# Gated cross-attention and a mixture of experts on one core: work moved at the seams between stages

## The chip, the core and the metric

The kernel runs on one core of a Trainium2 chip. The engines are TensorE (PE, with its weight loads as PEld), VectorE (DVE), ScalarE (ACT), GpSimd (POOL) and SyncE (SP, which only issues DMAs here). They have queues of their own and meet through semaphores. The metric is the device time in microseconds (us) of one execution; less is better.

## What is computed

One block of a gated model over x of 8 x 512 tokens with 1024 features: layer norm, cross-attention with 32 heads in 8 groups, a tanh gate, then a second layer norm, RMS norm, a router that picks 4 of 32 experts per token, the experts and one shared expert, and a second gate.

```python
def _L0_xattn_ref(X, encoder_output, causal_mask, padding_mask, Wq, bq, Wk, bk, Wv, bv, Wo, bo):
    q = X @ Wq.T + bq
    k = encoder_output @ Wk.T + bk
    v = encoder_output @ Wv.T + bv
    ...
    scores = jnp.einsum('bgrqd,bgkd->bgrqk', q, k) / jnp.sqrt(jnp.float32(HD))
    scores = jnp.where(causal_mask[None, None, None, :, :], -jnp.inf, scores)
    scores = jnp.where(padding_mask[:, None, None, None, :], -jnp.inf, scores)
    w = jax.nn.softmax(scores, axis=-1)
    out = jnp.einsum('bgrqk,bgkd->bgrqd', w, v)
    ...
    return out @ Wo.T + bo
...
x = x + jnp.tanh(g_xattn[0]) * _L0_xattn_ref(_layernorm(x, axis=-1), ctx_2048, ...)
x = x + jnp.tanh(g_ffn[0]) * _L0_ffn_ref(_layernorm(x, axis=-1), ...)
```

## The kernel before

Everything is float32. A product of two float32 matrices is made in three passes (`three_passes`, lines 113 to 115): each operand is split into a high part (a copy to the reduced type float32r, made by ACT) and a low part (the rest, a subtraction, made by DVE in `low_part`, line 128, or for the output weights by POOL, line 564), and high x high, high x low and low x high are added up in PSUM.

The program is a row of stages. Each is a `nc.Block()`, at whose end all engines meet at a barrier; inside one, each engine runs the list written for it, in that order, and waits on semaphores by hand.

- `project_queries`. Tokens come in tiles of 128 rows, 4 tiles to a batch of 512. For each tile DVE and ACT make the layer norm (`norm`, `root`; two alternating buffers `x_in`, `xn`), PE transposes it (line 294, 8 matmuls), ACT and DVE split it (`xt_hi`, `xt_lo`). For each batch PE multiplies by the query weights in 8 output blocks `m` of 128 columns, each over 8 row chunks `c`, so 24 matmuls a block and 8 x 24 a batch. The weights are loaded in 8 row chunks `c` of 128 x 1024 through two buffers `w_raw` and split (`w_hi`, `w_lo`) before the second tile's norm; PE waits for all eight (`w_lo >= KC`). Since a block `m` needs every row chunk `c`, the first product needs all of the weights. At its end SP loads the key and value weights and the first context into `ContextLoads`.
- `project_keys`. ACT and DVE split the whole key weights (128 x 2048), the whole value weights (128 x 2048) and the whole first context (128 x 4096); then PE makes, for each of 8 batches, keys in MK = 2 blocks of 24 matmuls and values in 4 blocks of 24 shorter ones. Results go to HBM by POOL's DMAs (`k_parts`, `v_rows`), as the queries did (`q_parts`).
- `attention`. 64 steps (8 batches x 8 groups), each of 4 heads `r`, software-pipelined: PE makes scores three heads ahead (line 678), DVE masks them and takes the least (line 629), ACT makes the exponentials (line 573), DVE the reciprocal of the sums, POOL the normalising products (`normalise`, line 552, 4 a head), PE transposes them (line 689), ACT and DVE copy the transposes out of PSUM (`left_keys` line 581, `right_keys` line 641), PE multiplies by the values (line 700) and ACT copies the result (`values_out`, line 587). SP loads queries and keys two steps ahead (`load`) and values (`load_values`). The output weights are loaded and split on the side: in each of the first 4 steps two row chunks (`chunks(i)`), through **one** buffer `w_raw`, both at the end of the step; the second one's load waits for the first one's subtraction on POOL. At the start the mask is loaded into `o_out`'s memory and turned to bf16 (`ms`), the row of ones under the queries is written, and the first two steps' operands are loaded.
- `close_attention`. For each of 32 token tiles: ACT and DVE split the attention's output `o_in`, PE multiplies by the output weights (48 matmuls into `c_acc`), DVE adds (`add`) the residual with the gated bias `xb` that POOL prepares (`add_bias`), norms, and PE makes the transposes and router logits of earlier tiles. At its start SP first loads the two gates, the bias, the norm's weights (each 512 KB when spread over 128 partitions) and the router's weights, then the first `o_in` and `x_in`; ACT and DVE first compute the gate and split the router's weights, and PE waits for these (`r_lo`).
- `rank_tokens` and `experts` follow; they take the larger part of the time and nothing in them is changed.

## Time and profile before

| | |
|---|---|
| runs shown | 6028.18, 6032.38, 6032.74 us (median 6032.38) |
| the profiled execution | 6028.75 us, its span 6027.2 us |
| PE busy | 5803.6 us, 96% of the span |
| DVE, ACT, POOL busy | 3010.2 (50%), 2287.0 (38%), 1500.9 (25%) |
| TensorE's granted clock, mean | 0.978 of full speed |

The span is what the engines' records cover; around it lie 1.6 us. Times in the trace count from the span's start. The stages lie so: `project_queries` from 0 to 433 us, `project_keys` to 632.7, `attention` to 1708.3, `close_attention` to about 2230, and the rest to 6027. The granted clock is 1.0 where TensorE runs at 2.4 GHz and 0.5 where it runs at 1.2 GHz; a value between is a stretch with both.

### The profile page before, as it was taken

How to read it: one execution, taken by the hardware profiler on the slowest of the kernel's cores; microseconds unless marked ns; L12 is line 12 of the kernel's file. 1: busy time of each engine (PE TensorE's matmuls, PEld its weight loads, DVE VectorE, ACT ScalarE, POOL GpSimd, SP SyncE). 2: the span in 40 equal slices, each digit the busy share in tenths (PEclk: the TensorE clock that was granted, in tenths of full speed). 3: DMA queues.
4: the chain of work that ended last, by engine and by line, in shares of the span. 5: the costliest groups of instructions: out<-in, count | busy, mean ns of one | idle time of the engine just before them, and what ended most of it. 6: DMA issues, size and time to landing. Idle time of an engine off the chain costs nothing.

```text
span 6027.2 us, 96060 instructions
## 1 busy us (share of the span) xinstructions
PE 5803.6 (96%) x30232; PEld 4676.2 (78%) x30234; DVE 3010.2 (50%) x5221; ACT 2287.0 (38%) x4264; POOL 1500.9 (25%) x1944
## 2 busy tenths in 40 slices
PE   7989799999989987999999999999999999999998
PEld 6879566666668875888888888888888888888887
DVE  4433599999967764222333343333333333334555
ACT  2222599999944431111323232323322233221110
POOL 0012466666633323222000000000000000002332
PEclk9999899999999988999999999999999999999999
DMA  3334333333333323542444443444434344335565
GB/s 136 136 146 143 95 77 83 85 82 85 82 114 127 135 112 113 188 157 91 147 143 143 143 158 127 146 139 146 139 118 139 132 139 146 111 132 190 200 215 191
DMA packets 312556, 803.68 MB, mean 133 GB/s; under 512 B 68688, under 2 KB 104184, under 8 KB 311648
## 3 DMA queue, kind: packets, MB, share of 16 engines
q1 hardware_dynamic: 188864, 385.56, 20.7%
q0 software_dynamic: 65808, 223.14, 11.3%
q10 hardware_dynamic: 57744, 193.49, 8.3%
q8 instruction: 42, 0.69, 0.0%
q14 instruction: 98, 0.80, 0.0%
HBM read 595.83 MB, written 231.39 MB: 137 GB/s over the span
## 4 chain that ended last, share of the span: by engine, by line
PE 61%; DVE 0%; ACT 0%; issue 0%; POOL 0%; DVEq 0%; POOLq 0%
PE e_gu L115 13%; PE e_gu L113 13%; PE e_gu L114 13%; PE e_y_ps L115 6%; PE e_y_ps L113 6%; PE e_y_ps L114 6%; PE e_xt_ps L1511 3%; PE e_at_ps L1549 2%; DVE e_y_out L1473 0%; DVE e_y_out L1464 0%; DVE e_xt_lo L128 0%; DVE e_at_lo L128 0%; DVE e_act L1483 0%; ACT e_act L1411 0%; ACT e_xt_hi L1380 0%
## 5 line engine op out<-in xcount | busy, mean ns | idle before, releaser
L1483 DVE TENSOR_TENSOR e_act<-e_act,e_gu 128x512 f32<-128x512 f32 x209 | 143.5, 686 | 1384.6 <-ACT e_act L1411 1384.6
L552 POOL TENSOR_SCALAR a_sm<-a_sm,a_rsum 128x512 f32<-128x512 f32 x1024 | 691.2, 694 | 330.3 <-DVE a_rsum L635 330.2
L1411 ACT ACTIVATE e_act<-e_gu 128x512 f32<-128x512 f32 x209 | 124.7, 597 | 1645.8 <-PE e_gu L115 1645.8
L573 ACT ACTIVATE a_sm<-a_sm,a_least 128x512 f32<-128x512 f32 x1024 | 736.4, 741 | 21.3 <-issue 16.7
L629 DVE CUSTOM_DVE_ANT_0 a_sm<-a_s,a_ms 128x512 f32<-128x512 f32 x1024 | 685.0, 691 | 25.6 <-PE a_s L678 18.8
L113 PE MATMUL e_y_ps<-e_w_hi,e_at_hi 128*128 128x512 f32 x1672 | 669.6, 400 | 7.3 <-DVE e_at_lo L128 7.3
L113 PE MATMUL e_gu<-e_w_hi,e_xt_hi 128*128 128x512 f32 x1712 | 675.8, 395 | 0.0
L115 PE MATMUL e_gu<-e_w_lo,e_xt_hi 128*128 128x512 f32 x1712 | 667.7, 390 | 0.0
L114 PE MATMUL e_gu<-e_w_hi,e_xt_lo 128*128 128x512 f32 x1712 | 667.0, 390 | 0.0
L115 PE MATMUL e_y_ps<-e_w_lo,e_at_hi 128*128 128x512 f32 x1672 | 653.8, 391 | 0.0
L114 PE MATMUL e_y_ps<-e_w_hi,e_at_lo 128*128 128x512 f32 x1672 | 652.6, 390 | 0.0
L113 PE MATMUL e_gu<-opening_w_hi,e_xt_hi 128*128 128x512 f32 x1632 | 645.3, 395 | 1.9 <-DVE e_xt_lo L128 1.9
L689 PE MATMUL a_tp<-a_ident,a_sm 128*128 128x128 f32 x4096 | 623.6, 275 | 15.1 <-POOL a_sm L552 9.3
L115 PE MATMUL e_gu<-opening_w_lo,e_xt_hi 128*128 128x512 f32 x1632 | 637.2, 390 | 0.0
L114 PE MATMUL e_gu<-opening_w_hi,e_xt_lo 128*128 128x512 f32 x1632 | 636.7, 390 | 0.0
L1333 POOL COPY e_index<-e_tokens 128x1 int32 x145 | 37.7, 260 | 2247.3 <-PE e_xt_ps L1511 2247.3
L689 PEld LDWEIGHTS a_tp<-a_ident,a_sm 128*128 128x128 f32 x4096 | 513.9, 141 | 99.8 <-POOL a_sm L552 13.4
L678 PE MATMUL a_s<-a_ks,a_qs 97*128 97x512 f32 x1024 | 505.4, 495 | 15.6 <-DMA a_ks<-mask_rows 14.8
L678 PEld LDWEIGHTS a_s<-a_ks,a_qs 97*128 97x128 f32 x1024 | 196.6, 192 | 237.5 <-DVE a_least L629 208.4
L115 PEld LDWEIGHTS e_gu<-e_w_lo,e_xt_hi 128*128 128x128 f32 x1712 | 321.3, 188 | 67.7
L114 PEld LDWEIGHTS e_gu<-e_w_hi,e_xt_lo 128*128 128x128 f32 x1712 | 321.8, 188 | 64.0
L113 PEld LDWEIGHTS e_gu<-e_w_hi,e_xt_hi 128*128 128x128 f32 x1712 | 321.6, 188 | 63.6
(211 smaller groups left out, 10622.6 us busy)
## 6 DMA issues: line engine op xcount, KB each, us to landing
opening_raw<-in_w SPq DMA_DIRECT2D x408, 512.0 KB, 4.3
y_rows<-e_y_out ACTq DMA_DIRECT2D x145, 512.0 KB, 2.6
a_qs<-q_parts SPq DMA_DIRECT2D x192, 256.0 KB
q_parts<-q_q_out POOLq DMA_DIRECT2D x64, 512.0 KB, 2.9
opening_x<-h_rows POOLq DMA_DIRECT2D x64, 512.0 KB, 5.1
e_base<-base_rows ACTq DMA_DIRECT2D x64, 512.0 KB, 6.7
y_rows<-h_rows SPq DMA_DIRECT2D x48, 512.0 KB, 4.6
q_x_in<-in_x SPq DMA_DIRECT2D x32, 512.0 KB, 3.5
```

Source lines behind the costliest of these rows:

```text
L113: nc.tensor.matmul(out, a[0], b[0], start=first, stop=False)
L114: nc.tensor.matmul(out, a[1], b[0], start=False, stop=False)
L115: return nc.tensor.matmul(out, a[0], b[1], start=False, stop=last)
L552: nc.gpsimd.tensor_scalar(sm[r][:, n, :], sm[r][:, n, :], rsum[:, r, n:n + 1], 1.0, ALU.mult, ALU.mult).then_inc(p_norm, 1)
L573: nc.scalar.activation(sm[r][:, n, :], sm[r][:, n, :], ACT.Exp, bias=least[:, r, n:n + 1], scale=-1.0, accum_out=total[:, r, n:n + 1]).the ...
L629: nc.vector.tensor_tensor_reduce(out=sm[r][:, n, :], in0=s1[BANK[r * ST + n]][:, :], in1=ms[:, n, :], scale=-SCALE, scalar=3.0e38, op0=ALU ...
L678: nc.tensor.matmul(s1[BANK[q]][:, :], qs[slot % 2][:, r, n * P:(n + 1) * P], ks[slot % 2][:, :], start=True, stop=True).then_inc(s1_ready, 1)
L689: done = nc.tensor.transpose(tp[kt // 2][:, kt % 2, n * P:(n + 1) * P], sm[r][:, n, kt * P:(kt + 1) * P], ident[:, :])
L1411: nc.scalar.activation(act_sb[:, :], gu[:, 0, :], ACT.Silu).then_inc(silu_ready, 1)
L1483: nc.vector.tensor_tensor(act_sb[:, :], act_sb[:, :], gu[:, 1, :], ALU.mult).then_inc(act_ready, 1)
L1511: done = nc.tensor.transpose(xt_ps[:, c, :], x[:, c * P:(c + 1) * P], ident[:, :])
L1549: done = nc.tensor.transpose(at_ps[:, c, :], act_sb[:, c * P:(c + 1) * P], ident[:, :])
```

## The change

It rewrites the openings of four stages and the place where the output weights are split.

1. **Query weights by output block.** `wq_t` is loaded and split in 8 column blocks `m` (128 x 8 x 128, pieces of 512 bytes) in place of 8 row chunks. The loads alternate with those of x on SP; a block is split after each tile's norm (blocks 0 to 3 before the first product, 4 to 7 inside the first batch, at `k` = 0 and 1). PE waits for block `m` ahead of product `m` only. The low parts of the last two blocks and `q_out` lie in memory of the new object `AttentionLoads`.
2. **First context in chunks.** ACT and DVE split the key weights and the first context in 8 alternating chunks of 256 and 512 columns; PE makes both key blocks chunk by chunk (`keys_chunk`). The value weights are split after that, the later contexts as before.
3. **Attention's first operands in the keys' stage.** The buffers `qs`, `ks`, `vs`, `ms` live in `AttentionLoads` from the start. The mask is loaded and converted, the rows of ones are written after the first batch of keys, and the operands of steps 0 and 1 are loaded after the last context.
4. **Output weights through two buffers**, one chunk after head 1 and one after head 3 of each of the first four steps.
5. **`close_attention`** loads `o_in` and `x_in` first and splits the values first; the gate and the router's weights come behind, and PE waits for the router's weights only before the first logits.

```diff
@@ project_queries, SP
-                for n in range(2):
-                    sp.dma_start(x_in[:, n, :], xv[n]).then_inc(x_loaded[n], 16)
-                for c in range(KC):
-                    after(sp, w_lo, c - 1)
-                    sp.dma_start(w_raw[:, c % 2, :], wv[c]).then_inc(w_in[c % 2], 16)
+                for n in range(ST + 4):
+                    after(sp, xn_ready, n - 1)
+                    sp.dma_start(x_in[:, n % 2, :], xv[n]).then_inc(x_loaded[n % 2], 16)
+                    ...
+                    for m in W_LOADS[n]:
+                        after(sp, w_lo, m - 1)
+                        sp.dma_start(w_raw[:, m % 2, :, :], wv[m]).then_inc(w_in[m % 2], 16)
@@ project_queries, PE
-                pe.wait_ge(w_lo, KC)
...
+                            if isinstance(i, int) and i == 0:
+                                pe.wait_ge(w_lo, m + 1)
@@ project_keys, SP and PE
+                sp.wait_ge(mask_stored, 16)
+                sp.wait_ge(k_stored[0], 16)
+                for s in range(2):
+                    sp.wait_ge(v_stored[s], 16 * ST // 2)
+                for i in range(2):
+                    first.queries_and_keys(sp, i, 0, i)
+                    first.values(sp, i, i)
...
-                pe.wait_ge(w_lo, 2)
+                for c in range(KC):
+                    pe.wait_ge(first_lo, 2 * c + 2)
+                    for m in range(MK):
+                        done = keys_chunk(m, 0, c)
@@ project_keys, DVE, after the first batch
+                        nc.vector.tensor_scalar(first.ms[:, :, :], ms_raw[:, :, :], MASKED, None, ALU.mult)\
+                            .then_inc(s_ones, 1)
+                        for s in range(2):
+                            nc.vector.memset(first.qs[s][first.D3:first.ROWS, :, :].bitcast(F32), 1.0)\
+                                .then_inc(s_ones, 1)
@@ attention, SP
-                    for c in chunks(i):
-                        after(sp, w_lo, c)
-                        sp.dma_start(w_raw[:, :], wo_t[c * P:(c + 1) * P, :]).then_inc(w_in, 16)
+                    for r in range(HPG):
+                        c = chunk(i, r)
+                        if c is not None and c + 2 < KC:
+                            sp.wait_ge(w_lo, c + 1)
+                            load_weights(c + 2)
@@ close_attention, PE
-                pe.wait_ge(r_lo, 1)
...
+                    if isinstance(i, int) and i == 0:
+                        pe.wait_ge(r_lo, 1)
```

How this moves instructions shows best on three queues. DVE at the start of `project_queries`, before: `q_w_lo` is the low part of the weights, `q_xt_lo` of a transposed tile, and BN_STATS to the write of `q_xn` is one norm.

```order
L128 TENSOR_TENSOR q_w_lo<-q_w_raw,q_w_hi 128x1024 [waits q_w_hi] x8
L243 BN_STATS q_stats<-q_x_in 128x6 [waits q_xn_ready,q_x_loaded1]
L244 BN_STATS q_stats<-q_x_in 128x6
L247 BN_AGGR q_mean_var<-q_stats 128x2 [waits q_ln_step]
L249 TENSOR_SCALAR q_var_eps<-q_mean_var 128x1 [waits q_ln_step]
L252 RECIPROCAL q_rstd<-q_std 128x1 [waits q_std]
L255 TENSOR_SCALAR q_xn<-q_x_in,q_mean_var,q_rstd 128x1024 [waits q_ln_step]
L128 TENSOR_TENSOR q_xt_lo<-q_tp,q_xt_hi 128x8x128 [waits q_tp_hi]
```

The same place now:

```order
L255 BN_STATS q_stats<-q_x_in 128x6 [waits q_xn_ready,q_x_loaded1]
L256 BN_STATS q_stats<-q_x_in 128x6
L259 BN_AGGR q_mean_var<-q_stats 128x2 [waits q_ln_step]
L261 TENSOR_SCALAR q_var_eps<-q_mean_var 128x1 [waits q_ln_step]
L264 RECIPROCAL q_rstd<-q_std 128x1 [waits q_std]
L267 TENSOR_SCALAR q_xn<-q_x_in,q_mean_var,q_rstd 128x1024 [waits q_ln_step]
L128 TENSOR_TENSOR q_w_lo<-q_w_raw,q_w_hi 128x8x128 [waits q_w_hi]
L128 TENSOR_TENSOR q_xt_lo<-q_tp,q_xt_hi 128x8x128 [waits q_tp_hi]
```

The eight subtractions of the weights no longer stand ahead of the second norm; one stands behind each norm.

ACT at the start of `project_keys`, before: the two weights and the first context whole, then the second context and the first keys.

```order
L384 CAST k_wk_hi<-context_w_raw 128x2048 [waits context_w_in]
L385 CAST k_wv_hi<-context_w_raw 128x2048
L391 CAST k_ct_hi<-context_first 128x4096 [waits context_loaded]
L391 CAST k_ct_hi<-k_c_in 128x4096 [waits k_c_loaded1,k_bias]
L402 ACTIVATE k_k_out<-k_k_acc,k_bk 128x512 [waits k_k_ready] x2
```

And now, the first chunks of eight such pairs:

```order
L454 CAST k_wk_hi<-context_w_raw 128x256 [waits context_loaded,context_w_in]
L455 CAST k_ct_hi<-context_first 128x512
L454 CAST k_wk_hi<-context_w_raw 128x256
L455 CAST k_ct_hi<-context_first 128x512
L454 CAST k_wk_hi<-context_w_raw 128x256
L455 CAST k_ct_hi<-context_first 128x512
```

The value weights' copy has moved behind the eighth pair.

ACT in `attention`, end of step 0 and start of step 1, before: `wo_hi` is the high part of the output weights, `a_pt` the copied transposes, `a_sm` the exponentials.

```order
L581 COPY a_pt<-a_tp 128x2x512 [waits a_tp_ready]
L573 ACTIVATE a_sm,a_total<-a_sm,a_least 128x512 [waits a_s1_least] x4
L581 COPY a_pt<-a_tp 128x2x512 [waits a_tp_ready]
L611 CAST wo_hi<-a_w_raw 128x1024 [waits a_w_in] x2
L573 ACTIVATE a_sm,a_total<-a_sm,a_least 128x512 [waits a_s1_least] x4
L581 COPY a_pt<-a_tp 128x2x512 [waits a_tp_ready]
```

Step 0 now:

```order
L659 COPY a_pt<-a_tp 128x2x512 [waits a_tp_ready]
L690 CAST wo_hi<-a_w_raw 128x1024 [waits a_w_in0]
L651 ACTIVATE a_sm,a_total<-a_sm,a_least 128x512 [waits a_s1_least] x4
L659 COPY a_pt<-a_tp 128x2x512 [waits a_tp_ready]
L651 ACTIVATE a_sm,a_total<-a_sm,a_least 128x512 [waits a_s1_least] x4
L659 COPY a_pt<-a_tp 128x2x512 [waits a_tp_ready]
L690 CAST wo_hi<-a_w_raw 128x1024 [waits a_w_in1]
```

The two casts that stood side by side are two heads apart and wait on a semaphore for each buffer. On POOL the subtractions (`wo_lo`) part in the same way: each stands between the normalising products of two heads.

## Rows read from the trace of the kernel before

**Rows 1.** Waits of PE up to 1800 us: engine, line, tile, releaser; total, times, longest.

```profile
PE q_tp L294 <- DVE q_xn L255: 36.1, 4, 22.5
...
PE c_acc L113 <- DVE c_ot_lo L128: 15.4, 1, 15.4
...
PE a_tp L689 <- POOL a_sm L552: 9.3, 5, 7.0
```

**Rows 2.** Timeline, start of project_queries: start, duration, instruction [idle before].

```profile
8.28 0.81 DVE L255 TENSOR_SCALAR q_xn<-q_x_in,q_mean_var,q_rstd 128x1024 f32<-128x1024 f32 x1
...
30.51 0.69 DVE L243 BATCH_NORM_STATS2 q_stats<-q_x_in 128x6 f32<-128x512 f32 x1
...
33.54 1.22 DVE L128 TENSOR_TENSOR q_xt_lo<-q_tp,q_xt_hi 128x1024 fp32r<-128x1024 f32 x1
...
47.78 0.77 PE L113 MATMUL q_acc<-q_xt_hi,q_w_hi 128*128 128x512 f32 x1
```

**Rows 3.** DMA issues of close_attention's values, in pieces of 512 bytes: median us to landing.

```profile
c_o_in<-o_cols SPq DMA_DIRECT2D x32, 512.0 KB, 4.1
```

**Rows 4.** Timeline, start of project_keys, all engines.

```profile
433.26 1.90 ACT L384 CAST k_wk_hi<-context_w_raw 128x2048 fp32r<-128x2048 f32 x1 [10.11 <-PEq L173]
...
440.50 4.43 DVE L128 TENSOR_TENSOR k_ct_lo<-context_first,k_ct_hi 128x4096 fp32r<-128x4096 f32 x1 [0.81 <-ACT k_ct_hi L391]
442.68 3.61 ACT L391 CAST k_ct_hi<-k_c_in 128x4096 fp32r<-128x4096 f32 x1 [2.21 <-DMA k_c_in<-in_ctx_t]
442.81 3.47 POOL L364 TENSOR_SCALAR k_mask_row<-k_mask_raw 8x512 f32<-8x512 uint8 x1 [17.70 <-DMA k_mask_raw<-in_mask_b]
...
445.07 0.77 PE L113 MATMUL k_k_acc<-k_ct_hi,k_wk_hi 128*128 128x512 f32 x1 [22.65 <-DVE k_ct_lo L128]
...
458.63 0.28 PE L113 MATMUL k_v_acc<-k_wv_hi,k_ct_hi 128*128 128x256 f32 x1
```

**Rows 5.** Timeline, start of attention, POOL and PE.

```profile
633.06 0.29 POOL L122 TENSOR_SCALAR_AFFINE_SELECT a_ident<-a_ident 128x128 f32<-128x128 f32 x1
...
642.00 6.78 PE L678 MATMUL a_s<-a_ks,a_qs 97*128 97x512 f32 x11 [14.76 <-DMA a_ks<-mask_rows]
```

**Rows 6.** Timeline of ACT in attention: first casts, step 5's and step 63's copy.

```profile
665.78 1.05 ACT L611 CAST wo_hi<-a_w_raw 128x1024 fp32r<-128x1024 f32 x1
672.74 1.04 ACT L611 CAST wo_hi<-a_w_raw 128x1024 fp32r<-128x1024 f32 x1 [5.91 <-DMA a_w_raw<-in_wo_t]
...
768.33 0.72 ACT L573 ACTIVATE a_sm<-a_sm,a_least 128x512 f32<-128x512 f32 x1
...
769.79 0.59 ACT L587 COPY a_o_out<-a_pv 128x512 f32<-128x512 f32 x1
...
1687.81 0.59 ACT L587 COPY a_o_out<-a_pv 128x512 f32<-128x512 f32 x1
```

**Rows 7.** Timeline of POOL, end of attention's step 0.

```profile
663.73 2.69 POOL L552 TENSOR_SCALAR a_sm<-a_sm,a_rsum 128x512 f32<-128x512 f32 x4 [0.95 <-DVE a_rsum L635]
666.91 2.37 POOL L564 TENSOR_TENSOR wo_lo<-a_w_raw,wo_hi 128x1024 fp32r<-128x1024 f32 x1 [0.49 <-ACT wo_hi L611]
```

**Rows 8.** Timeline, start of close_attention, SP, ACT and POOL.

```profile
1708.28 0.35 SPq L795 DMA_DIRECT2D kept_gate<-in_g_xattn  x1
...
1710.63 0.52 SPq L807 DMA_DIRECT2D c_o_in<-o_cols  x1
...
1717.62 1.04 ACT L850 CAST c_ot_hi<-c_o_in 128x1024 fp32r<-128x1024 f32 x1 [1.40 <-DMA c_o_in<-o_cols]
...
1719.33 3.08 POOL L826 TENSOR_TENSOR c_xb<-c_x_in,c_bo_wide 128x1024 f32<-128x1024 f32 x1 [0.41 <-DMA c_x_in<-in_x]
```

**Rows 9.** Stretches: us, busy (x) of PE, PEld, DVE, ACT, POOL, granted clock, DMA.

```profile
776.00:840.00 64.00, 63.55 (x453) 41.88 (x451) 62.48 (x163) 61.96 (x149) 43.23 (x65) 1.00 0.34 88
1690.00:1696.00 6.00, 5.94 (x50) 3.85 (x49) 3.59 (x8) 4.65 (x11) 4.82 (x8) 1.00 0.12 46
...
1808.00:1812.00 4.00, 2.70 (x11) 2.25 (x11) 3.77 (x5) 2.82 (x3) 2.20 (x1) 0.63 0.10 39
```

More of the change, by code:

```diff
@@ L336, in project_keys @@
         v_acc = [t.ps(f"v_acc{s}", [P, KV]) for s in range(2)]
-        s_bias, w_in, w_hi, w_lo = t.sem("bias"), context.w_in, t.sem("w_hi"), t.sem("w_lo")
+        s_bias, w_in, wv_hi, wv_lo = t.sem("bias"), context.w_in, t.sem("wv_hi"), t.sem("wv_lo")
+        first_hi, first_lo, s_mask, s_ones = t.sem("first_hi"), t.sem("first_lo"), t.sem("mask"), t.sem("ones")
         c_loaded, c_hi, c_lo = [context.loaded, t.sem("c_loaded1")], t.sem("c_hi"), t.sem("c_lo")
@@ L528, in load_values, with load_weights @@
                     carry(sp, ticks)
-                    sp.dma_start(vs[slot % RING][:, :, :], vv[i]).then_inc(v_in[slot % RING], 16)
-                for i in range(2):
-                    load(i, 0, i)
-                    load_values(i, i)
+                    first.values(sp, i, slot % RING)
+                def load_weights(c):
+                    sp.dma_start(w_raw[:, c % 2, :], wo_t[c * P:(c + 1) * P, :]).then_inc(w_in[c % 2], 16)
+                for c in range(2):
+                    load_weights(c)
                 def step(i, quarter, slot):
@@ L608, in step @@
                             store(i - 2, slot % 2)
-                    for c in chunks(i):
-                        act.wait_ge(w_in, 16 * (c + 1))
-                        nc.scalar.copy(w[0][:, c, :], w_raw[:, :]).then_inc(w_hi, 1)
+                        c = chunk(i, r)
+                        if c is not None:
+                            act.wait_ge(w_in[c % 2], 16 * (c // 2) + 16)
+                            nc.scalar.copy(w[0][:, c, :], w_raw[:, c % 2, :]).then_inc(w_hi, 1)
                     if not within(i + 1, STEPS):
@@ L871, in _ @@
                 high_of_values(1, 0, 1)
+                act.wait_ge(s_wide, 64)
+                nc.scalar.activation(kept.gate[:, :], kept.gate[:, :], ACT.Exp, scale=2.0).then_inc(s_gate, 1)
+                act.wait_ge(r_in, 16)
+                nc.scalar.copy(rt[0][:, :, :], rt_raw[:, :, :]).then_inc(r_hi, 1)
                 def step(i, half, slot, last):
```

241 lines of the change are left out of this document (138 added, 103 removed).

## The prediction, made before the changed kernel was run

> **What bounds the kernel now.** I read the page's busy times first: PE is busy for 96% of the span, so a change can win only where PE stands still or runs slow. The waits of PE up to 1800 us come next [rows 1]. They are few and each has a place: 36.1 us at the first transposes, 15.4 at the opening of `close_attention`, and 9.3 behind POOL in attention, one of them 7.0 long. Two more show as the idle time in front of a stage's first product: 22.65 us at `project_keys` [rows 4] and 14.76 at `attention` [rows 5]. Last I read the timeline at each place for the chain that ends such a wait. Attention itself, away from its start, leaves nothing: of 64 us PE is busy 63.55, DVE 62.48 and ACT 61.96 [rows 9], so in a step without extra work three engines are full at once. What the change does not touch (all of the experts) I take as unmoved.
>
> **1. Query weights by block.** Before, the first product starts at 47.78 [rows 2]. The new chain starts at 9.1, when the first tile's norm is written (8.28 + 0.81). Four rounds follow on DVE, each one norm (from 30.51 to 33.54: 3.03 us), one low part of weights and one of the tile (1.22 each, the first at the price of the second, being of the same size): 5.47 a round, 31.0 at the end of the fourth. PE's last transposes lie beside that, so the product starts at about 31: a gain of 16.8 us. ACT's copies lie beside the norm. The loads must keep up: x tile `n` and block `m` now share SP's queue, and SP waits for the low part two blocks back before it loads, with x tiles queued behind that wait. The block loads come in pieces of 512 bytes; the nearest row with such pieces lands in 4.1 us [rows 3]. A buffer is free one round (5.47 us) before its next use is due at least, so a load of about 4.1 fits with 1 us to spare. The other four blocks add 2 x 1.22 to DVE at `k` = 0 and 1: 3.03 + 3.66 and two short output operations are below the 10.9 us that PE takes for two blocks (half of the 13.56 below is 6.8 cold; warm, 24 matmuls take 5.5), so nothing waits. If loads were late by 1 us a round the gain would be 12; if a DVE round were as short as ACT allows it would be 18. I take 16.8.
>
> **2. First context in chunks.** The stage opens at 433.26 and PE starts at 445.07 [rows 4]. Now PE needs one chunk pair: on ACT 768 columns, between 0.7 us (433.26's 1.90 for 2048 columns, scaled) and 1.0 with a fixed part for each instruction; on DVE 768 columns at 4.43 / 4096, 0.8 to 0.9. PE starts at about 434.9: a gain of 10.1. ACT and DVE then make a pair in about 1.0 us, PE uses one in 1.7 us on average (48 matmuls in 13.56, from 445.07 to 458.63, the first of them at half clock), so PE is not starved. The value weights come last: ACT ends the pairs at 441.3 and the copy (1.90) at 443.2, DVE ends its part at about 445.4, and PE wants it at 434.9 + 13.56 = 448.5. The second context's copy starts at 443.2 in place of 442.68 and still ends in time. Mask conversion and the rows of ones fall on DVE between the first and second batch, where PE has a whole batch's products queued. Range 8 to 10.5.
> One row speaks against this order: POOL's mask row, 8x512, takes 3.47 us from 442.81 while DVE works on the context [rows 4]. If DVE had to stand back until POOL ends (446.3), its part of the value weights would end at 448.5, just when wanted, and the next context 1 us late: a cost of 0 to 1, inside the range. The Trainium skill (SBUF — State Buffer, § Who interferes with whom) says that a DVE instruction with two SBUF inputs and a GpSimd one that reads SBUF exclude each other for the whole instruction, the one that issues first going on. By that rule the loss would be this 0 to 1 us; the row's long POOL time agrees with it, though it does not prove it.
>
> **3. Attention's first operands.** PE starts at 642.00 although the stage is open and POOL has the identity at 633.35 [rows 5]; it waits for the first operands' load, and DVE has written the mask and ones by then. With the operands there, PE starts at about 633.4: a gain of 8.6. The moved loads (14 of operands and values, one of the mask) go out on SP behind the last context, three batches ahead of the stage's end, with nothing queued behind them that the stage needs. The floor is the stage's barrier, which stays. Range 6 to 9.
>
> **4. Output weights.** This is the largest term. The clean step is (1687.81 - 769.79) / 58 = 15.83 us, from the same copy in steps 5 and 63 [rows 6]. Step 0 ends at 665.78 and step 4 at 768.33: 102.55 us for four steps where clean ones take 63.3, so the eight casts cost 39.2 us. In each of the four steps ACT waits about 5.9 for the second load [rows 6], DVE and PE stop behind it, and after the longest stop PE runs at half clock. With two buffers each load has a head or more of time, about 8 us, against 4.1 of landing. What stays: ACT must still make eight casts of 1.05 us, in steps in which it has about 0.5 us to spare (61.96 of 64 busy), so at least 6 us in all. POOL's chain is as long: behind a cast stand the subtraction 2.37, the next normalising products 2.69 [rows 7] and the transposes (ten matmuls with the scores between them, at 64 us for 453 [rows 9]: 1.4), so ACT's copy of them comes 6.5 us after the cast, and it would come then anyway (two heads less a cast). So 0.7 to 1.0 a cast; I take 7 us in all and a gain of 32. From above: if no part of POOL's 2.37 is hidden, 18 us in all, a gain of 21.
> SP now waits for a low part behind `load(i + 2)`; queued behind it are `load(i + 3)`'s operands, which are wanted a step later, so no one waits.
>
> **5. Opening of close_attention.** The first DMA goes out at 1708.28, the values' load at 1710.63, and its copy starts at 1717.62, since over 1 MB goes ahead of it [rows 8]. PE starts 1.04 and 1.23 us later, after 15.4 us idle [rows 1]. Now the load goes out at 1708.3 and lands in 4.1 [rows 3]: PE starts at about 1715.2, 5 us earlier. The cover: the bias and the gate now land behind 2 MB, and POOL's `xb` (3.08 us, ended at 1722.4 before) may come only at 1726 to 1729, where the first product ends at 1728. So I take 4, range 1 to 6.
>
> **The sum.** 16.8 + 10.1 + 8.6 + 32 + 4 = 71.5 us. Against the profiled execution: 6028.75 - 71.5 = 5957.3. That execution lies 3.6 us below the median of the runs (6032.38), so I forecast 5961. The bounds added up: 12 + 8 + 6 + 21 + 1 = 48 and 18 + 10.5 + 9 + 35 + 6 = 78.5, thus 5954 to 5984 by the median.
>
> **Rivals.**
> *The clock falls at the casts.* A stop of PE of about 1.3 us with short matmuls before it was followed by half clock in `close_attention`: granted 0.63 from 1808 to 1812 [rows 9]; the matmuls of 512 columns there are cold for about 13, 2.6 us lost. If each of the eight casts brought that, it would cost 8 x 2.6 = 21 more: 5982. Against it: in attention's last steps PE stops for 0.9 us every 3 us and the clock stays at 1.00 [rows 9]. The Trainium skill (TensorE: Matmul & The Clock Gate, § HAM oscillation) describes a kernel that is throttled again at every tile by its waits; taken over to each cast it would give this rival's time, and the two rows above show both outcomes.
> *One seam gives nothing*, since another wait takes the place of the one removed (in the queries' stage a load that SP holds back behind `w_lo`, or at attention's start another operand). Against it stand the slacks above. It would cost 9 to 17: about 5974.
> *Slower than before.* Attention's three engines are all within 4% of full. If the new order in the first steps left the pipeline in another rhythm, with a stop that lets the clock fall once in each of the 60 later steps, it would cost 60 x 2.6 = 156 us: 6117. It decides against the change from 71.5 / 60 = 1.2 us a step. For it: nothing in the code brings the heads back to the old spacing. Against it: the steps after 768 in the profile found their rhythm again after four much larger disturbances.
>
> **How the numbers follow.** The forecast, 0.72, by 5961. Clock or casts dearer 0.14, by 5982. A seam without gain 0.08, by 5974. Slower 0.03, by 6117. That losses of the kinds above together eat nearly all of it, about 6030, 0.03. The range 5946 to 5986 holds the first three nearly whole; I let it reach 8 us below the sum's best bound, as the sum counts no gain from shorter cold stretches. A measurement of this kernel tells 0.2% (12 us) from no change: faster 0.94 (the first three), same 0.03, slower 0.03.
>
> **What would show it.** In the changed profile the first query product should stand near 31 us, the idle before the keys' first product near 12.5 in place of 22.65, that before attention's first score near 6.2, that before `close_attention`'s near 10. ACT's wait for output weights (5.9 four times) should be gone, and steps 1 to 4 of attention should take 17 to 18 us each. Wrong would be: granted clock below 0.9 after attention's step 1, a clean step other than 15.83, or PE waiting for `w_lo` in the first batch.

## The result, and the profile after

Over four runs each, the changed kernel takes 5955.4 us in the median (5952.8 to 5963.8), the kernel before 6032.6 (6028.2 to 6034.1). The ratio is 0.9876, with a 95% interval of 0.9859 to 0.9893: 1.2% faster. The forecast was 5961, the range 5946 to 5986. The profiled execution of the changed kernel is the 5963.84 one (span 5962.3), 8 us above its own median; the section on the reasons comes back to that.

The waits of PE up to 1800 us, as in [rows 1], in the changed kernel:

```profile
PE q_tp L311 <- DVE q_xn L267: 20.2, 5, 8.0
PE k_k_acc L113 <- DVE k_ct_lo L128: 12.9, 1, 12.9
PE c_acc L113 <- DVE c_ot_lo L128: 10.2, 1, 10.2
PE a_tp L762 <- POOL a_sm L629: 7.4, 9, 1.9
PE a_s L751 <- POOL a_ident L122: 6.2, 1, 6.2
```

Every place of the prediction is there with less: 36.1 became 20.2, 22.65 became 12.9, 14.76 became 6.2 (another releaser now ends it: POOL's identity, no load), 15.4 became 10.2. The wait behind POOL keeps its sum, but as nine of 1.9 us at most in place of one of 7.0.

The timeline at the starts of the queries' and the keys' stage, which answers to [rows 2] and [rows 4] (start, duration, instruction, and in brackets the idle time before it):

```profile
7.06 0.81 DVE L267 TENSOR_SCALAR q_xn<-q_x_in,q_mean_var,q_rstd 128x1024 f32<-128x1024 f32 x1
...
13.16 1.22 DVE L128 TENSOR_TENSOR q_xt_lo<-q_tp,q_xt_hi 128x1024 fp32r<-128x1024 f32 x1
...
18.47 1.22 DVE L128 TENSOR_TENSOR q_xt_lo<-q_tp,q_xt_hi 128x1024 fp32r<-128x1024 f32 x1
...
29.07 1.22 DVE L128 TENSOR_TENSOR q_xt_lo<-q_tp,q_xt_hi 128x1024 fp32r<-128x1024 f32 x1
...
30.34 0.79 PE L113 MATMUL q_acc<-q_xt_hi,q_w_hi 128*128 128x512 f32 x1 [0.31 <-DVE q_xt_lo L128]
...
417.69 0.79 PE L113 MATMUL k_k_acc<-k_ct_hi,k_wk_hi 128*128 128x512 f32 x1 [12.89 <-DVE k_ct_lo L128]
...
430.95 0.28 PE L113 MATMUL k_v_acc<-k_wv_hi,k_ct_hi 128*128 128x256 f32 x1
```

The first product of the queries stands at 30.34 and follows 0.05 us behind the fourth low part of a transposed tile (29.07 + 1.22). From the keys' first product to the values' first are 13.26 us (13.56 before): PE is not starved by the chunks.

ACT in attention, steps 2 to 6, 62 and 63, with two of the eight casts. The copies at L665 mark the steps, as in [rows 6]:

```profile
648.56 1.05 ACT L690 CAST wo_hi<-a_w_raw 128x1024 fp32r<-128x1024 f32 x1
...
650.92 0.57 ACT L665 COPY a_o_out<-a_pv 128x512 f32<-128x512 f32 x1
...
657.43 1.06 ACT L690 CAST wo_hi<-a_w_raw 128x1024 fp32r<-128x1024 f32 x1
...
668.45 0.57 ACT L665 COPY a_o_out<-a_pv 128x512 f32<-128x512 f32 x1
...
701.56 0.59 ACT L665 COPY a_o_out<-a_pv 128x512 f32<-128x512 f32 x1
...
717.29 0.58 ACT L665 COPY a_o_out<-a_pv 128x512 f32<-128x512 f32 x1
...
1603.59 0.59 ACT L665 COPY a_o_out<-a_pv 128x512 f32<-128x512 f32 x1
...
1619.26 0.59 ACT L665 COPY a_o_out<-a_pv 128x512 f32<-128x512 f32 x1
```

A step with two casts takes 17.53 us (650.92 to 668.45, and 17.53 again to the next copy), a clean one (1619.26 - 701.56) / 58 = 15.82, as before. No cast waits for its load any more. Step 5's copy stands at 701.56 where it stood at 769.79: 68.2 us, of which 35.9 were won before attention's first score (606.07 for 642.00).

The opening of `close_attention`, for [rows 8]:

```profile
1639.82 0.38 SPq L873 DMA_DIRECT2D c_o_in<-o_cols  x1
...
1644.10 1.04 ACT L917 CAST c_ot_hi<-c_o_in 128x1024 fp32r<-128x1024 f32 x1 [6.96 <-DMA c_o_in<-o_cols]
...
1645.18 1.22 DVE L128 TENSOR_TENSOR c_ot_lo<-c_o_in,c_ot_hi 128x1024 fp32r<-128x1024 f32 x1 [12.92 <-ACT c_ot_hi L917]
...
1646.55 0.76 PE L113 MATMUL c_acc<-wo_hi,c_ot_hi 128*128 128x512 f32 x1 [10.15 <-DVE c_ot_lo L128]
...
1656.24 2.40 POOL L898 TENSOR_TENSOR c_xb<-c_x_in,c_bo_wide 128x1024 f32<-128x1024 f32 x1
...
1659.98 1.28 DVE L978 SCALAR_TENSOR_TENSOR c_x<-c_acc,kept_gate,c_xb 128x1024 f32<-128x1024 f32 x1 [5.12 <-PE c_acc L115]
```

The load is issued first and its copy starts 4.28 us later. The late bias chain ends at 1658.64, and DVE takes it up at 1659.98 behind the product: covered, by 1.3 us.

The stretches of attention after the start, with the granted clock as in [rows 9]:

```profile
640.00:660.00 20.00, 18.89 (x134) 12.00 (x133) 18.48 (x49) 19.91 (x46) 17.10 (x20) 1.00 0.52 131
660.00:680.00 20.00, 18.56 (x132) 11.67 (x130) 18.16 (x48) 19.88 (x45) 17.96 (x22) 1.00 0.48 130
```

ACT is full in the steps with casts, PE has 1.1 to 1.4 us of 20 free, and the clock stays at the higher of its two levels.

### The profile page after: what moved, and what is told of

Its sections match the earlier page's. It is cut to its first block, busy times and chain, and to the rows that moved or that the text cites. A ratio compares the mean times of both kernels' runs of the same rounds, so it can differ in the third digit from the quotient of the medians.

```text
span 5962.3 us, 96060 instructions
## 1 busy us (share of the span) xinstructions
PE 5801.5 (97%) x30233; PEld 4669.3 (78%) x30234; DVE 3006.2 (50%) x5235; ACT 2285.8 (38%) x4278; POOL 1498.8 (25%) x1944
## 4 chain that ended last, share of the span: by engine, by line
PE 62%; DVE 0%; issue 0%; ACT 0%; POOL 0%; DVEq 0%; POOLq 0%
PE e_gu L113 13%; PE e_gu L115 13%; PE e_gu L114 13%; PE e_y_ps L115 6%; PE e_y_ps L113 6%; PE e_y_ps L114 6%; PE e_xt_ps L1581 3%; PE e_at_ps L1619 2%; DVE e_y_out L1543 0%; DVE e_y_out L1534 0%; DVE e_xt_lo L128 0%; DVE e_at_lo L128 0%; DVE e_act L1553 0%; ACT e_act L1481 0%; ACT e_xt_hi L1450 0%
## 5 line engine op out<-in xcount | busy, mean ns | idle before, releaser
L708 DVE CUSTOM_DVE_ANT_0 a_sm<-a_s,first_ms 128x512 f32<-128x512 f32 x1024 | 686.1, 691 | 21.1 <-PE a_s L751 15.5
L762 PEld LDWEIGHTS a_tp<-a_ident,a_sm 128*128 128x128 f32 x4096 | 509.5, 140 | 95.5 <-POOL a_sm L629 11.5
L751 PE MATMUL a_s<-first_ks,first_qs 97*128 97x512 f32 x1024 | 501.5, 492 | 7.0 <-POOL a_ident L122 6.2
L751 PEld LDWEIGHTS a_s<-first_ks,first_qs 97*128 97x128 f32 x1024 | 194.8, 190 | 225.5 <-DVE a_least L708 210.4
```

Source lines behind the costliest of these rows:

```text
L708: nc.vector.tensor_tensor_reduce(out=sm[r][:, n, :], in0=s1[BANK[r * ST + n]][:, :], in1=ms[:, n, :], scale=-SCALE, scalar=3.0e38, op0=ALU ...
L751: nc.tensor.matmul(s1[BANK[q]][:, :], qs[slot % 2][:, r, n * P:(n + 1) * P], ks[slot % 2][:, :], start=True, stop=True).then_inc(s1_ready, 1)
L762: done = nc.tensor.transpose(tp[kt // 2][:, kt % 2, n * P:(n + 1) * P], sm[r][:, n, kt * P:(kt + 1) * P], ident[:, :])
```

## The experiments

The traces give six marks for every kernel: the first product of the queries, of the keys, attention's first score, and the first products of `close_attention` and of the experts, and how long the experts take from their first gate product to the last. Medians are compared only with the kernel before as it ran beside them. Of the experiments, w_alone, w_undone, pairs_ahead, best and after_ruler ran on one chip (7), after_again, before_again, act_twice and pool_twice on another (14), the other three on a third (12). All times in us:

| kernel | median | before, beside it | queries | keys | score | close | experts | experts' length |
|---|---|---|---|---|---|---|---|---|
| before | 6032.6 | | 47.8 | 445.1 | 642.0 | 1720.3 | 2306.3 | 3689.3 |
| after | 5955.4 | 6032.6 | 30.3 | 417.7 | 606.1 | 1646.5 | 2233.8 | 3697.5 |
| w_alone | 5995.5 | 6025.0 | 48.0 | 444.9 | 640.7 | 1686.3 | 2272.3 | 3689.0 |
| w_undone | 5990.4 | 6025.0 | 30.1 | 417.5 | 605.9 | 1679.5 | 2268.0 | 3689.3 |
| pairs_ahead | 5967.9 | 6025.0 | 30.0 | 418.0 | 606.5 | 1658.3 | 2245.6 | 3689.5 |
| after_again | 5959.7 | 6027.9 | 30.4 | 418.2 | 606.4 | 1647.8 | 2232.2 | 3697.1 |
| before_again | 6031.3 | 6027.9 | 48.1 | 444.4 | 640.1 | 1718.5 | 2301.4 | 3697.4 |
| act_twice | 5967.1 | 6027.9 | 30.3 | 417.2 | 605.5 | 1655.6 | 2243.1 | 3697.5 |
| pool_twice | 5988.6 | 6027.9 | 30.3 | 417.2 | 605.7 | 1669.4 | 2254.2 | 3688.9 |
| close_sp_undone | 5963.7 | 6032.0 | 31.1 | 418.1 | 605.9 | 1651.6 | 2237.2 | 3689.5 |
| q_pool | 5959.8 | 6032.0 | 31.1 | 418.3 | 608.3 | 1649.5 | 2237.6 | 3692.4 |
| pool_quarters | 5953.0 | 6032.0 | 30.8 | 418.4 | 606.6 | 1641.4 | 2228.3 | 3689.5 |
| best | 5948.9 | 6028.7 | 29.4 | 416.0 | 604.8 | 1638.9 | 2224.7 | 3689.2 |
| after_ruler | 5958.2 | 6028.7 | 30.3 | 418.2 | 606.5 | 1647.3 | 2234.7 | 3689.3 |

**One part alone, and all but that part.** The output weights' part put into the kernel before, and taken out of the changed one:

```diff
-        w_raw = t.sb("w_raw", [P, DM], F32)
+        w_raw = t.sb("w_raw", [P, 2, DM], F32)
...
-            return range(i * per_step, (i + 1) * per_step) if isinstance(i, int) and i < RING else ()
+            return 2 * i + r // 2 if isinstance(i, int) and i < KC // 2 and r % 2 == 1 else None
```

> The kernel before with only the output weights' part of the change: two buffers loaded ahead, one cast of ACT and one subtraction of POOL at the end of every second head of attention's steps 0 to 3. Theory (the seams are independent of each other, so each part is worth alone what it is worth in the whole): 32 us faster than before (21 to 35), about 6000 us, the steps 1 to 4 of attention 17 to 18 us each and nothing else moved. Rival (the parts help each other: with the operands' and mask's loads still at attention's start, the weights' loads queue with them and ACT waits for the first ones): two casts wait 2 to 6 us, so 20 to 28 us faster.

> The changed kernel with the output weights' part undone (one buffer, two chunks at the end of each of the steps 0 to 3, the load asked for there); the other four parts stay. Theory: 32 us slower than the changed kernel and 40 us faster than before (16.8 + 10.1 + 8.6 + 4 = 39.5), about 5993 us; ACT again waits about 5.9 us four times. Rival (part of the 77 us between the medians is no seam at all but comes from the experts' stage, which the change does not touch): the time from the first product of close_attention's second pass on differs by several us from one execution to the next, and the two kernels' medians do not add up to the whole.

Alone the part is worth 29.5 us by the medians (ratio 0.9954, 0.9941 to 0.9968), and 32.7 from attention's first score to `close_attention`'s first product (1045.6 for 1078.3). ACT has no wait for a weights' load in it, so the rival falls. Without the part, ACT stands again as in [rows 6]; its largest wait from 600 to 760 is

```profile
ACT wo_hi L681 <- DMA a_w_raw<-in_wo_t: 24.9, 4, 6.5
```

and the kernel gains 34.6 us (0.9947, 0.9933 to 0.9960). At the experts' first product the two are 34.0 and 38.3 us ahead of the kernel before, 72.3 together, where the whole change is ahead by 72.5: the parts add up. The medians do not, quite: 29.5 + 34.6 = 64.1 against 77.2 in the first comparison and 70.5 later on the same chip as the two parts. The rival of the second expectation begins to show.

**What made the 32 us: the load or the place?** Two buffers and early loads stay, but both casts of a step stand together after its last head:

```diff
-            return 2 * i + r // 2 if isinstance(i, int) and i < KC // 2 and r % 2 == 1 else None
+            return (2 * i, 2 * i + 1) if isinstance(i, int) and i < KC // 2 and r == HPG - 1 else ()
```

> The changed kernel, two buffers and loads ahead as there, but both casts of a step together at the end of its last head, as before the change, in place of one at every second head. It parts the two things that the change does to the output weights. Theory A (the 32 us came from the wait for the second load, 5.9 us four times with what stood behind it; where the casts stand matters little): within 4 us of the changed kernel, at most 5960. Theory B (the spreading matters, since POOL's two subtractions of 2.4 us in a row keep PE's transposes back): each of the four places costs 2 to 4 us more than two single casts, 8 to 16 us in all, 5963 to 5971, and PE shows a wait for POOL of 3 us or more four times.

The ratio is 0.9905 (0.9890 to 0.9920), and Theory B holds. Attention's part is 11.4 us longer than in the changed kernel (1051.8 for 1040.4), 2.9 for each of the four places. PE's wait for POOL from 606 to 720, and two stretches:

```profile
PE a_tp L760 <- POOL a_sm L629: 12.5, 5, 3.0
```

```profile
640.00:660.00 20.00, 18.21 (x112) 11.77 (x110) 15.89 (x40) 16.11 (x36) 13.99 (x17) 0.86 0.32 81
660.00:680.00 20.00, 17.47 (x112) 11.11 (x112) 15.71 (x39) 17.27 (x40) 15.15 (x19) 0.91 0.44 113
```

So some 21 of the 32 us come from the two buffers and the load asked for ahead, and 11 from spreading the casts. The granted clock falls here, where PE stops for up to 3.0 us; in the changed kernel, with 1.9 at most, it did not.

**Whose time is a cast's price?** ACT's cast made twice, and POOL's subtraction made twice, each in the changed kernel:

```diff
+                            nc.scalar.copy(w[0][:, c, :], w_raw[:, c % 2, :]).then_inc(twice, 1)
+                            act.wait_ge(twice, c + 1)
                             nc.scalar.copy(w[0][:, c, :], w_raw[:, c % 2, :]).then_inc(w_hi, 1)
```

> The changed kernel, each of ACT's eight casts of the output weights made twice, one after the other, into the same place (with a wait for the first in between, under 0.1 us). Theory (ACT has 0.5 us to spare in a step, so its time is the price of a cast): 8 x 1.05 = 8.4 us slower than the changed kernel, 7 to 9.5. Rival (some other engine sets the price and ACT catches up in the head without a cast): 0 to 4 us slower.

> The changed kernel, each of POOL's eight subtractions for the low part made twice. Theory (POOL's chain is as long as ACT's, as the prediction has it: behind a cast stand the subtraction, the next products and the transposes): each further 2.4 us is on the path nearly whole, 8 x 2.4 = 19 us slower, 15 to 20, PE waiting for POOL's products 3 us and more. Rival (POOL has a head without a cast between two to catch up and only ACT's time counts): 0 to 6 us slower.

From the first score to `close_attention`'s first product, act_twice takes 1050.1 us and pool_twice 1063.7, where after_again of the same chip takes 1041.4: 8.7 and 22.3 more. The ratios are 0.9897 (0.9882 to 0.9913) and 0.9933 (0.9919 to 0.9947). By the medians the two take 7.4 and 28.9 us more than after_again. Both rivals fall. Act_twice came as expected; pool_twice's 22.3 lies above the 15 to 20 expected, and its median farther still: its four other runs (5986.4 to 5989.2) are 10 us and more above the profiled one (5976.2). That one had the short length of the experts (see below), so the long one could make 8 of it, but those runs have no trace. A cast of 1.05 costs 1.09 when made twice, a subtraction of 2.38 costs 2.79. It is one chain: cast, subtraction, the next normalising products, transposes; whatever is added to either link comes out at the end. The part above 2.38 probably goes with the clock, which pool_twice shows below 1.00 where PE stops for up to 4.2 us:

```profile
PE a_tp L766 <- POOL a_sm L630: 23.5, 9, 4.2
```

```profile
620.00:640.00 20.00, 15.27 (x88) 11.70 (x85) 15.14 (x41) 16.41 (x37) 17.33 (x16) 0.83 0.31 79
```

**The rulers.** Both kernels once more, unaltered.

> The changed kernel once more, unaltered, as the ruler for the others of this call and to settle where the first profiled execution of it lost what its seams had gained. The four other profiled executions (the kernel before and three variants) take 3689.0 to 3689.5 us from the first to the last product of the experts, that one took 3697.5. Theory (a matter of that one execution): 3689 to 3690 us here, the first product of the experts at 2233 to 2235 as there, and a profiled time of about 5956 us. Rival (the change itself slows the experts, by a buffer's place or the phase in which they start): 3697 us again and 5963 us.

> The kernel before, unaltered, profiled on this chip. It tells how far the seams' positions move from chip to chip. Theory: the first products of the stages within 2 us of where they stood (47.8, 445.1, 642.0, 1720.3, 2306.3), and the difference to the changed kernel on this chip 72 to 74 us, as the seams in the trace have it. Rival (the 77 us between the first medians are real and the seams account for 73 only): 76 to 78 us here too.

Neither answer of the first expectation is right. The experts take 3697.1 us again in the changed kernel, as its rival says, but 3697.4 in the kernel before on the same chip too, so the change is not what lengthens them. And here the medians are 68.2 us apart (5959.7 and 6027.9), less than either answer of the second: the experts' first product of before_again stands at 2301.4, 4.9 earlier than in the first profile, so the seams differ by 69.2 (2301.4 - 2232.2) on this chip and by 72.5 in the first two profiles. Two rows of before_again, by tile (count; least, median and largest ns; first and last start):

```profile
L115 PE MATMUL e_gu<-e_w_lo,e_xt_hi x1712: 389/389/397, 2867.5 to 5998.8; 128*128 128x512 f32 x191
L113 PE MATMUL e_gu<-opening_w_hi,e_xt_hi x1632: 389/389/792, 2301.4 to 5430.9; 128*128 128x512 f32 x182
```

The experts go from 2301.4 to 5998.8, 3697.4 us. The last run of the changed kernel (after_ruler, below) has the short length, 5924.0 - 2234.7 = 3689.3:

```profile
L115 PE MATMUL e_gu<-e_w_lo,e_xt_hi x1712: 389/389/398, 2799.8 to 5924.0; 128*128 128x512 f32 x191
L113 PE MATMUL e_gu<-opening_w_hi,e_xt_hi x1632: 389/389/792, 2234.7 to 5357.4; 128*128 128x512 f32 x182
```

**The opening of `close_attention`.** Only SP's order as before:

```diff
-                load(0, range(2))
                 sp.dma_start(kept.gate[:, 0:1], gates[0].partition_broadcast(P)).then_inc(s_wide, 16)
...
+                load(0, range(2))
                 load(0, range(2, ST))
```

> The changed kernel with only SP's order at the opening of close_attention as before: gates, wide bias, norm weights and router first, then the first two tiles (ACT's, DVE's and PE's own order stays as changed). Theory: PE's idle time before the first product goes back from 10.2 to about 15.3 us, and by the first product of the experts 3.9 of these 5.2 us are left, as 1.3 are lost again inside close_attention by the changed kernel: 4 us slower. Rival (the 1.3 us are lost by the late gate and bias chain, which lands behind the tiles): with SP's old order the 1.3 come back and the stage is within 1 us of the length it had before (586.0 from first product to the experts' first).

The ratio is 0.9891 (0.9874 to 0.9907), and PE's idle time is 15.14 us again (10.15). From attention's last copy to the experts' first product this kernel takes 600.6 us (1636.63 to 2237.2), the changed one 597.2 (1636.56 to 2233.8), the one before 601.2 (1705.12 to 2306.3). So SP's order alone is worth 3.4 of the part's 4.0. That is no more than this length varies in one kernel (597.2 here, 594.1 in after_again), but q_pool and pool_quarters, on the same chip as this run and with SP's new order, have 597.9 and 597.2. From first product to the experts' first it takes 585.6, below the 586.0 of before, against 587.3 in the changed kernel, which is what the rival says; but after_again has 584.4 and before_again 582.9, so this length moves by more than the 1.3 in question, and where they go stays open.

**POOL beside DVE in the queries' start.** The low parts of four blocks of query weights go from DVE to POOL:

```diff
+                for m in range(ST):
+                    pool.wait_ge(w_hi, m + 1)
+                    nc.gpsimd.tensor_tensor(w[1][m], w_raw[:, m % 2, :, :], w[0][m].bitcast(F32), ALU.subtract)\
+                        .then_inc(w_lo, 1)
...
-                    low_of_weights(n - 1)
```

> The changed kernel, the low parts of the first four blocks of query weights on POOL in place of DVE (POOL is idle there; it took 2.4 us for the same size in attention). Theory A (the two engines work side by side): each of DVE's four rounds is shorter by its 1.22, so the first product of the queries stands at 30.3 - 4.9 = 25.5 and the kernel is 5 us faster. Theory B (as the Trainium skill, SBUF - State Buffer, section Who interferes with whom, has it: a DVE instruction with two SBUF inputs, or in a fast mode, and a GpSimd one that reads SBUF exclude each other for the whole instruction): POOL's 2.4 us stand in DVE's way in every round, the round is as long as now or longer, 5.3 to 6.5 us, the first product at 30 to 35 and the kernel 0 to 5 us slower. A load that comes late, since its buffer is free 1.2 us later, would show as a wait for DMA in either.

The ratio is 0.9879 (0.9862 to 0.9895). The first product stands at 31.1, so Theory A's gain did not come, but Theory B's reason is not there either. The second and third round:

```profile
17.92 2.35 POOL L205 TENSOR_TENSOR q_w_lo<-q_w_raw,q_w_hi 128x1024 fp32r<-128x1024 f32 x1 [2.72 <-ACT q_w_hi L227]
```

```profile
18.79 1.22 DVE L128 TENSOR_TENSOR q_xt_lo<-q_tp,q_xt_hi 128x1024 fp32r<-128x1024 f32 x1 [0.83 <-ACT q_xt_hi L222]
20.82 0.69 DVE L259 BATCH_NORM_STATS2 q_stats<-q_x_in 128x6 f32<-128x512 f32 x1 [0.81 <-DMA q_x_in<-in_x]
```

POOL takes 2.35 and DVE 1.22 us side by side, neither longer than alone. DVE's own work in a round did shrink to 4.1 us, but now it waits 0.83 in every round for ACT, whose cast of the weights stands ahead of that of the tile, and in one round for x, which SP holds back behind POOL's low part. DVE's instruction has one operand in SBUF and one in PSUM here, so Theory B applied the rule to a case outside it: the Trainium skill (SBUF — State Buffer, § Who interferes with whom) says that a DVE instruction with at most one SBUF input does not contend with GpSimd, unless it runs in a 2-port mode. The trace agrees (1.22 and 2.35 us). True cases of the exclusion are in the last section.

**Output weights on POOL in quarters.**

```diff
+                            f = slice(r * 2 * P, (r + 1) * 2 * P)
+                            nc.gpsimd.tensor_copy(w[0][:, c, f], w_raw[:, c % 2, f]).then_inc(w_hi, 1)
+                            pool.wait_ge(w_hi, 4 * c + r + 1)
+                            nc.gpsimd.tensor_tensor(w[1][:, c, f], w_raw[:, c % 2, f], w[0][:, c, f].bitcast(F32),
+                                                    ALU.subtract).then_inc(w_lo, 1)
```

> The changed kernel, ACT's share of the output weights taken off it: POOL makes both parts, in quarters of 256 columns, one at every head of attention's steps 0 to 3 and 60 to 63. The last call showed that what is added to ACT's cast or to POOL's subtraction comes out whole (9.7 and 22.8 us in the trace for eight times 1.1 and 2.4), so cast, subtraction, products and transposes are one chain at each place. Theory (the price of a cast is the part of that chain that sticks out of a head, and POOL is idle 1.2 us in every head): a quarter on POOL is about 1.2 us, fits, and steps 1 to 4 take 15.8 to 16.2 us in place of 17.5: 5 to 7 us faster than the changed kernel. Rival (POOL's copy costs more than its subtraction, or ACT gains nothing as DVE and PE are as full): each of the 32 heads sticks out by 0.3 us or more, 10 us slower.

```profile
642.94 0.40 POOL L645 CAST wo_hi<-a_w_raw 128x256 fp32r<-128x256 f32 x1
643.42 0.73 POOL L647 TENSOR_TENSOR wo_lo<-a_w_raw,wo_hi 128x256 fp32r<-128x256 f32 x1
644.14 2.69 POOL L630 TENSOR_SCALAR a_sm<-a_sm,a_rsum 128x512 f32<-128x512 f32 x4
```

A quarter takes 1.20 us with what lies between (642.94 to 644.14) and fills POOL's idle time in a head. From copy to copy it is 15.92 and 15.50 us in the two steps with quarters and 15.60 in the next, which has none (648.11, 664.03, 679.53, 695.13): the casts cost next to nothing there. From the first score to step 5's copy the theory's gain is there in full, 88.5 us (695.13 - 606.6) for 95.5. Some 1.4 of it is lost again by `close_attention`'s first product, behind the quarters of the last four steps: attention's part is 1034.8 us long for 1040.4, a gain of 5.6; the ratio to the kernel before is 0.9871 (0.9854 to 0.9887). The run changes two things at once, the size of the pieces and the engine that makes the cast; no run parts them.

**The two together**, with ACT's order turned round in the first rounds:

```diff
+                    high_of_transposed(n - 1, n - 1, 0)
                     high_of_weights(n - 1)
-                    high_of_transposed(n - 1, n - 1, 0)
```

> Two things together on top of the changed kernel: POOL makes both parts of the output weights in quarters (as in pool_quarters), and POOL makes the low parts of the first four blocks of query weights, this time with ACT's order turned round so that the cast of the transposed tile comes ahead of the cast of the weights (in q_pool DVE stood idle 0.8 us in every round behind ACT, not behind POOL). Theory: DVE's round is 2.93 + 1.15 = 4.1 us in place of 5.3, the first product of the queries at 25.5 to 26.5 and the experts' first at 2222 to 2224 (pool_quarters 2228.3, less 4 to 5), 11 us or 0.18% faster than the changed kernel. Rival (SP's queue takes DVE's place: a tile of x waits behind the load of a block, which waits for POOL's low part, ended 1.2 us later than DVE's): DVE waits for its tile 1 us in every round and the first product stays at 29 to 31.

> The changed kernel, unaltered, as the ruler for the run beside it. Theory: the seams where they stood (first products at 30.4, 418, 606.3, 1647, 2233) and the experts at one of the two lengths met so far, 3689 or 3697.5 us, without regard to the kernel; its median 0.987 to 0.989 of the kernel before. Rival (the lengths belong to a kernel's code): 3697.5 here for the third time, and never 3689 with the changed kernel.

The best kernel takes 5948.9 us (ratio 0.9871, 0.9855 to 0.9888), the changed one beside it 5958.2 (0.9886, 0.9869 to 0.9902): 9.3 us or 0.16% less, which the medians alone hardly tell; the traces do, with the experts' first product at 2224.7 for 2234.7. Of these 10 us the queries' start brings only 0.9. One round is 4.15 us long as the theory has it, and then the rival comes, with 3.08 us:

```profile
16.70 2.35 POOL L205 TENSOR_TENSOR q_w_lo<-q_w_raw,q_w_hi 128x1024 fp32r<-128x1024 f32 x1 [1.80 <-ACT q_w_hi L227]
...
19.08 0.38 SPq L188 DMA_DIRECT2D q_w_raw<-in_wq_t  x1
19.50 0.58 SPq L183 DMA_DIRECT2D q_x_in<-in_x  x1
...
20.04 0.69 DVE L259 BATCH_NORM_STATS2 q_stats<-q_x_in 128x6 f32<-128x512 f32 x1 [3.08 <-DMA q_x_in<-in_x]
```

POOL ends at 19.05, SP issues the block's load at 19.08, and what was queued behind it only then.

## Why the prediction was right, and where it was not

**Queries, 16.8 forecast, 17.4 measured** (47.78 to 30.34). The chain was the one described, and three of its numbers were a little off in both directions: it started at 7.87 and not at 9.1, its first round was longer (DVE waited 1.1 us for the second tile of x), and the others took 5.3 and not 5.47. No low part was waited for in the first batch.

**Keys, 10.1 forecast, 9.8 measured** (12.89 us of idle time for 22.65). The possible quarrel of POOL's mask row with DVE, put at 0 to 1 us, cost nothing: DVE was first and was not held up.

**Attention's first operands, 8.6 forecast, 8.6 measured** (6.16 for 14.76), and POOL's identity is the next thing in line, as supposed.

**Output weights, 32 forecast, 32.3 measured** (step 5's copy 68.23 us earlier, less 35.93 at the first score). The price of a cast was put at 0.7 to 1.0; a step with two of them is longer by 17.53 - 15.82 = 1.71, so 0.86 each. The reason given was right too, that ACT's cast and POOL's chain both count: act_twice and pool_twice show that they are one chain, in which all that is added to either comes out. What the prediction did not say is how the gain splits: 21 from the early loads, 11 from the spreading.

**Opening of `close_attention`, 4 forecast, 4.0 measured** (601.2 to 597.2 from attention's last copy to the experts' first product). PE starts 5.2 us earlier against the 5 worked out, and 1.3 are gone by the experts, but not in the place named for it: the bias chain ended ahead of the product, so that cover held, and the loss is within what this length varies by. The second pair of profiles gives 4.0 again (598.1 in before_again, 594.1 in after_again).

**The sum, 71.5 forecast.** The trace has 73.8 at `close_attention`'s first product and 72.5 at the experts'.

**The rivals.** The clock never fell at a cast, so 5982 did not come. The mechanism is real, though: in pairs_ahead and pool_twice, with stops of up to 3.0 and 4.2 us, the granted clock fell. The casts as placed bring 1.9 at most. No seam gave nothing, and the later steps kept their 15.82 us.

**The step that missed** is the last one, "against the profiled execution ... all of the experts I take as unmoved". The changed code does not touch them, but their length is not one number. In nine of 14 profiled executions it was 3688.9 to 3689.5 us, in four 3697.1 to 3697.5, and in one 3692.4; both the kernel before and the changed one show the short and the long. The first profile of the changed kernel met the long one and lost 8 of its 72.5 us there (5963.84), the profile of before the short one (6028.75). With the short length that execution would have taken 5955.6, where its three other runs lie (5952.8, 5955.3, 5955.5). By the experts' first product the change is worth 72.5 us in the first pair of profiles and 69.2 in the second; the medians said 77.2, 68.2 and 70.5 on three occasions, and 77.2 holds some luck. The forecast of 5961 was made from a sum of 71.5 and a median that stood 3.6 us above the profiled run; 5.6 us too slow, of which 1.0 is the sum. The rest is no seam; the experts' two lengths are enough for it, but the unprofiled runs have no trace that would show it there. What lengthens the experts stays open: PE is busy throughout in both cases, the median of a matmul is 389 ns in both, and the 8.2 us are spread over the stage as a slightly lower rate of PE (last section).

## What to carry to other kernels

An extra task in a pipeline whose engines are all nearly full costs what its whole chain of engines sticks out of a beat, not what one engine spends on it: cut to the size of the idle time that one engine has in each beat (here 1.2 us of POOL's), it was nearly free. Ask for its load a beat ahead, and count PE's stops: those of 1.9 us at most cost their length, those of 3.0 the clock as well. Their length alone does not decide it: in [rows 9] a stop of about 1.3 us behind short matmuls was followed by half clock. Where a sum is set against a median, find out first by how much the untouched stages differ between executions of the same kernel; here it was 8 us, more than any error of the sum.

## What was not expected of the hardware

**DVE and POOL exclude each other.** POOL's mask row (8x512, from uint8) starts while DVE makes a low part from two operands in SBUF, at quite different moments, and ends always the same time behind it. In the kernel before DVE ends at 444.93 and POOL at 446.28 [rows 4], and in the changed kernel:

```profile
424.54 2.29 DVE L128 TENSOR_TENSOR k_wv_lo<-context_w_raw,k_wv_hi 128x2048 fp32r<-128x2048 f32 x1 [0.34 <-ACT k_wv_hi L456]
```

```profile
425.64 2.56 POOL L432 TENSOR_SCALAR k_mask_row<-k_mask_raw 8x512 f32<-8x512 uint8 x1 [18.15 <-DMA k_mask_raw<-in_mask_b]
```

DVE ends at 426.83, POOL at 428.20, 1.37 later. In 13 of the 14 profiled executions this difference is 1.35 to 1.37 us while POOL's duration reads 1.60 to 3.47; in q_pool, where it starts behind DVE's end, it takes 1.51. So POOL stands still until DVE has ended, and the duration in the trace is mostly waiting. DVE's 2.29 and 4.43 never change, as it is always first there.

The other way round it is DVE that waits. In `close_attention` POOL's `xb` and DVE's low part of the values both read two operands in SBUF; where POOL is first, the changed kernel shows

```profile
1674.04 2.40 POOL L898 TENSOR_TENSOR c_xb<-c_x_in,c_bo_wide 128x1024 f32<-128x1024 f32 x1 [2.84 <-DVE c_x L978]
```

```profile
1674.44 3.08 DVE L128 TENSOR_TENSOR c_ot_lo<-c_o_in,c_ot_hi 128x1024 fp32r<-128x1024 f32 x1 [0.54 <-ACT c_ot_hi L917]
```

DVE's 1.22 us became 3.08, and it ends 1.08 behind POOL. The prediction's 3.08 us for `xb` [rows 8] is such a wait too, behind DVE's low part: not held up, `xb` takes 2.40. By the rule of the Trainium skill (SBUF — State Buffer, § Who interferes with whom), the instruction issued first keeps the ports to its end: the rows of the mask and of `xb` agree, to 0.02 us in the mask's. One instruction does not: POOL's multiplication of the bias by the gate (128x1024, 1653.30 to 1656.15 in the changed kernel) did not hold up DVE's low part of the router's weights, which began at 1654.43 and took 0.43 us, as a subtraction of its size (128x256) does in the keys' stage (0.42). In the kernel before, the same pair 0.19 us apart made DVE's take 1.20, and still it ended 1.46 us ahead of POOL's end. With one operand in PSUM (q_pool) nothing of the exclusion is seen.

**The experts' length has two values**, 3689 and 3697 us, with either kernel ahead of them, with no wait and no fall of the granted clock to show for it. What differs is how many matmuls PE gets through. Two stretches of q_pool, whose experts take 3692.4 us, then one of the changed kernel's first profile (3697.5) and one of after_ruler (3689.3), each of 300 us with PE busy all the time:

```profile
2287.60:2587.60 300.00, 300.00 (x1423) 249.38 (x1422) 64.13 (x85) 36.60 (x68) 80.43 (x119) 1.00 0.51 172
4387.60:4687.60 300.00, 300.00 (x1426) 250.01 (x1426) 102.18 (x125) 84.45 (x125) 21.47 (x34) 1.00 0.35 124
```

```profile
4383.80:4683.80 300.00, 300.00 (x1423) 249.26 (x1422) 99.82 (x123) 83.64 (x125) 21.31 (x34) 1.00 0.35 122
```

```profile
4384.70:4684.70 300.00, 300.00 (x1426) 249.98 (x1425) 102.47 (x125) 84.48 (x125) 21.51 (x34) 1.00 0.37 128
```

The first count is PE's: 1423 matmuls in the long execution, 1426 in the short one, a difference of 0.2%, which is 8 us in 3690. Q_pool begins at the lower rate and goes over to the higher one between 3200 and 3500 us, inside the untouched stage, so the rate is not fixed by the kernel's code. The chip may have a part in it: on chip 7 all five executions were short, on chip 14 three of four were long. What sets the rate is not shown.
